# The bias product of an out projection: 128 rows and 512 columns in place of twice 64 rows and 256 columns

### What does this kernel compute?

```python
# B=4, L=512, D=256, 16 heads; context of 64 rows; 8 experts of width 1024, top 2
x = x + xattn(layernorm(x), ctx, ctx)      # ends with: out @ We + be
x = x + moe_ffn(layernorm(x))              # softmax router, top 2 of 8, gelu
```

### What was edited?

The bias product is given all 128 rows and the 512 columns of a bank: `one_r` and `be_r` grow from 64 to 128 rows, and the new rows are zero in both. One bias product for each bank reads `be_r` twice by a broadcast and opens the bank; the products of both halves accumulate on it. One memset is added at the start, and the wait for it.

```diff
-        be_r = sb("be_r", [64, D], F32R)
-        one_r = sb("one_r", [64, P], F32R)
+        be_r = sb("be_r", [P, D], F32R)
+        one_r = sb("one_r", [P, P], F32R)
...
-            a.activation(be_r[:, :], be_b[:, :], ACT.Identity).then_inc(a_be, 1)
+            a.activation(be_r[0:64, :], be_b[:, :], ACT.Identity).then_inc(a_be, 1)
...
+            v.memset(be_r[64:P, :].bitcast(F32), 0.0).then_inc(v_one, 1)
...
-                pe.wait_ge(v_one, 3)
+                pe.wait_ge(v_one, 4)
                 pe.wait_ge(v_at, KD * b + KD)
+                bias_2 = be_r[:, :].rearrange("p (a n) -> p a n", a=1).broadcast_to([P, 2, D])
                 for n in range(2):
+                    mm(bankB[n][:, :], one_r[:, :], bias_2, start=True, stop=False, skip_group_check=True)
                     for h in range(2):
                         o = slice((2 * n + h) * P, (2 * n + h + 1) * P)
                         out_ = bankB[n][:, h * D:(h + 1) * D]
-                        mm(out_, one_r[:, :], be_r[:, :], start=True, stop=False)
                         for k in range(KD):
-                            last = three(out_, at_h[:, k, o], at_l[:, k, o],
-                                         we_h[:, k, :], we_l[:, k, :], False, k == KD - 1)
+                            mm(out_, at_h[:, k, o], we_h[:, k, :], start=False, stop=False, skip_group_check=True)
+                            mm(out_, at_h[:, k, o], we_l[:, k, :], start=False, stop=False, skip_group_check=True)
+                            last = mm(out_, at_l[:, k, o], we_h[:, k, :], start=False, stop=(k == KD - 1),
+                                      skip_group_check=True)
                     last.then_inc(p_proj, 1)
```

### What did one profiled run look like?

One profiled execution on the slowest core, in us unless ns is written; L12 is line 12 of the kernel. 1 busy time (PEld: TensorE's weight loads), 2 busy tenths in 40 slices (PEclk: granted clock), 3 DMA queues, 4 the chain that ended last, 5 costly groups with the idle time before them and its releaser, 6 DMA issues.

```text
span 419.6 us, 9018 instructions
## 1 busy us (share of the span) xinstructions
PE 384.8 (92%) x2235; PEld 311.9 (74%) x2236; DVE 239.8 (57%) x690; ACT 195.7 (47%) x357; POOL 164.1 (39%) x253
## 2 busy tenths in 40 slices
PE   8889898989998889898999999999999999999960
PEld 6666675666666569896888888888888888888850
DVE  4584876899799767762327637373823643332320
ACT  3445425335434346334447747474734744443420
POOL 2324021211302121146464664555465464546441
PEclk9999999999999999999999999999999999999995
DMA  8912010400311111543227656464732222222121
GB/s 269 335 65 100 0 52 0 153 32 21 91 62 51 53 52 52 170 122 55 50 40 208 167 139 161 120 178 105 206 71 38 38 40 49 36 40 38 38 38 13
DMA packets 26388, 37.22 MB, mean 89 GB/s; under 512 B 4704, under 2 KB 17440, under 8 KB 26368
## 3 DMA queue, kind: packets, MB, share of 16 engines
q1 hardware_dynamic: 19312, 26.98, 19.3%
q0 software_dynamic: 7056, 9.99, 14.9%
HBM read 27.18 MB, written 9.79 MB: 88 GB/s over the span
## 4 chain that ended last, share of the span: by engine, by line
PE 71%; DVE 10%; DMA 5%; SPq 4%; ACT 3%; issue 3%; POOL 2%; POOLq 0%; DVEq 0%; ACTq 0%
PE bankC L1573 14%; PE bankC L1219 9%; PE bankC L1221 9%; PE bankC L1220 9%; PE bankC L1574 7%; PE bankB L1551 6%; PE bankA L1313 2%; DMA out<-xn,se 2%; PE bankA L1543 2%; PE bankB L1219 2%; PE bankB L1314 1%; DVE nmax L790 1%; PE bankC L1301 1%; DMA raw<-down 1%; DVE at_l L821 1%
## 5 line engine op out<-in xcount | busy, mean ns | idle before, releaser
L1573 PE MATMUL bankC<-dn_w,qk_h 128*128 x256 | 94.4, 407 | 1.2 <-DVE qk_l L1154 1.2
L1574 PE MATMUL bankC<-dn_w,qk_l 128*128 x256 | 71.9, 281 | 0.0
L460 POOL DMA_INDIRECT out<-x2T,idx_s x32 | 51.5, 1610 | 18.5 <-issue 18.5
L1573 PEld LDWEIGHTS bankC<-dn_w,qk_h 128*128 128x128 f32 x256 | 48.2, 188 | 11.6 <-issue 1.4
L1219 PE MATMUL bankC<-up_w,xnT_h 128*128 (+1 forms) x128 | 53.1, 415 | 1.0 <-DVE xnT_l L1148 1.0
L1161 DVE SCALAR_TENSOR_TENSOR x2T<-bankC,gate,x2T 128x256 f32<-128x256 f32 x32 | 15.4, 483 | 61.8 <-ACT x2T L682 45.5
L1221 PE MATMUL bankC<-up_w,xnT_l 128*128 (+1 forms) x128 | 50.7, 396 | 0.0
L1220 PE MATMUL bankC<-up_w,xnT_h 128*128 (+1 forms) x128 | 50.6, 395 | 0.0
L1574 PEld LDWEIGHTS bankC<-dn_w,qk_l 128*128 128x128 f32 x256 | 48.2, 188 | 0.0
L677 ACT ACTIVATE raw<-bankC 128x512 f32<-128x512 f32 x64 | 38.4, 599 | 20.3 <-PE bankC L1221 20.3
L450 POOL DMA_INDIRECT xr<-rows,idx_g x35 | 38.5, 1100 | 19.3 <-issue 19.3
(11 more groups left out here) (258 smaller groups left out, 819.0 us busy)
## 6 DMA issues: line engine op xcount, KB each, us to landing
xall<-up SPq DMA_DIRECT2D x24, 256.0 KB
xall<-down SPq DMA_DIRECT2D x24, 256.0 KB
rows<-xr SPq DMA_DIRECT2D x4, 528.0 KB
raw<-up SPq DMA_DIRECT2D x4, 512.0 KB, 4.6
raw<-down SPq DMA_DIRECT2D x4, 512.0 KB, 5.3
out<-xall SPq DMA_DIRECT2D x4, 512.0 KB, 2.8
xall<-x SPq DMA_DIRECT2D x1, 1536.0 KB, 9.6
cst<-const SPq DMA_DIRECT2D x1, 640.0 KB, 8.1
```

What stands on the lines that cost most here:

```text
L460: g.indirect_dma_start(out, bass.IndirectOffsetOnAxis(idx_s[:, n:n + 1], 0), y[n], None, bounds_check=T + P - 1, compute_op=ALU.add).then_ ...
L1573: mm(bankC[:, 2, :], hT_h[:, o], wd, start=(m == 0), stop=False)
L1574: last = mm(bankC[:, 2, 0:D], hT_l[:, o], wd[:, 0:D], start=False, stop=(m == KF - 1))
```

### How long did it take before?

| | before |
|---|---|
| time, median of 3 runs | 421.69 us |
| span of the profiled execution | 419.6 us |
| PE (TensorE matmul) busy | 384.8 us, 92%, 2235 instructions |
| DVE (VectorE) busy | 239.8 us, 57%, 690 instructions |
| ACT (ScalarE) busy | 195.7 us, 47%, 357 instructions |
| chain that ended last | PE 71%, DVE 10%, DMA 5%, SPq 4%, ACT 3% |

### What happened to the run time?

About level: a run takes 0.44% less time than it did.

| | before | after |
|---|---|---|
| time, median | 421.69 us (22 runs, 420.09 to 424.86) | 420.51 us (22 runs, 417.34 to 422.39) |
| ratio to the kernel before, 95% interval | | 0.9956 [0.9939, 0.9973] |
| span of the profiled execution | 419.6 us | 420.6 us |
| mean granted TensorE clock of it | 0.987 | 0.979 |
| PE busy | 384.8 us, 2235 instructions | 385.4 us, 2227 instructions |

What follows compares the result with a forecast made beforehand. TensorE was taken to pace the out projection; two of four batches pay 2 x 1.6 = 3.2 us, perhaps 0.1 less for VectorE's norm, so 421.7 - 3.1 = 418.6 us, range 416.9 to 420.3.

Steps and rivals of the forecast that it cites:

- What a bias product costs: In the out projection on TensorE, one 64-row bias product costs about 0.52 us, the excess put down to the change of shape.
- What a batch saves: In the out projection, a bank goes from 2 x 0.52 to 0.24 us, a batch from 2.08 to 0.48, 1.6 less.
- Which batches pay: Of four out projections, only those of batches 0 and 3 are on the path: 2 x 1.6 = 3.2 us.
- The end gains nothing: In batches 1 and 2, VectorE's backlog means residual and norm start no earlier, so the shorter projection gains nothing.
- moves forward as a whole: The expert phase after the projections is the same work and starts earlier: 421.7 - 3.1 = 418.6 us.
- only the number of bias products counts: Rival for the out projection: the step between shapes costs nothing, a bank saves 0.52 us, time about 419.6 us.
- all four batches pay: Rival for the out projection: the middle batches also shorten the time, giving 415.5 us.
- the expert weight loads, which start earlier, do harm: Rival: loads starting 1.6 us earlier slow the early experts' scatter and gathers by more than is gained, 422.7 us.

### Why was the prediction right in its mechanism and 1.2 us too high in its gain?

- **What a bias product costs.** The forecast said that a bias product over 64 rows among products of 128 rows costs 0.52 us, most of it by the step between shapes. With four products of 256 columns as before but over 128 rows, each took 0.12 us and the kernel was as fast as with the whole change (420.27 us, ratio 0.9957 against 0.9956). With 512 columns over 64 rows, a product still cost 0.62 us against 0.24 us over 128 rows. The rows are the cause: the excess is 0.40 us at 256 columns and 0.38 us at 512. The Trainium skill, on the page TensorEngine Tiling (Array Packing), under Key Properties, says that "Changing tiling mode (not just tile) drains the TensorE"; the same page, under Available Configurations, lists 64 rows as another mode than 128. The traces fit that, with 0.4 us for a product of the other mode and back.
- **What a batch saves.** Forecast 1.6 us, measured 1.37 us, in the first batch and in the last (4.74 to 3.37 us for a projection in both). The term that was too large is the first bias product of a batch. It was counted at 0.52 us like the others, but TensorE waits 0.93 us ahead of it, and the step into the other shape lies in that wait. Before it cost (53.06 - 52.56) - 0.12 = 0.38 us, and the new one costs 0.31 us.
- **Which batches pay.** Forecast: the first and the last alone. Right. With the new product in the two middle batches alone the ratio was 0.9992 [0.9962, 1.0021]; in the first and last alone it was 0.9907 [0.9875, 0.9939]. So the gain of work is 2 x 1.37 = 2.7 us. It shows whole in the runs with the highest mean clocks: the changed kernel had 417.3, 417.5 and 418.2 us in its three at 0.989 and 0.990, the kernel before a median of 420.25 us in its thirteen at 0.991, 2.7 us more. No trace was kept of these runs, so that the clock fell in none of them is inferred.
- **"The end gains nothing" in the middle batches, and the rest "moves forward as a whole".** This is the step that failed. The forecast took the middle batches to add nothing and the granted clock to stay as it was, at a cost of zero and without a reason. VectorE sets the pace of the middle batches, TensorE's 1.4 us saved in each is taken up there (one wait of 0.16 us for the slot products became four, 0.57 us in all), and the granted clock of the changed kernel is lower over its runs. In the changed kernel the mean clock over the runs was 0.983 against 0.985 to 0.986 before. From its runs at 0.990 (417.5 us) to those at 0.978 and 0.979 (median 421.3 us) lie 3.8 us over 0.0115 of clock, 3.3 us for 0.01. So the 0.0026 that it lost against the 0.9855 of before (from the 87 runs beside the experiments) is an estimated 0.9 us, and 2.7 - 0.9 = 1.8 us, close to the measured 1.9 us. It is rough: the mean clock holds the tail too, where half clock costs nothing, and the difference of 0.0026 is itself known to no better than about 0.002. The traces give a second price: each of the three falls in the changed kernel's profile cost 1.3 to 1.6 us, so 0.9 us is some 0.6 falls more for each run. Of those three falls only the one near 99 us lies in the middle batches.
- **How far that is shown.** The strongest pair differs in the middle batches alone. With the bias products ahead of the wait and the weight products reordered in all four batches the kernel took 421.33 us (ratio 0.9993 [0.9971, 1.0016], mean clock 0.972); in the first and last alone it took 417.18 us (0.9904 [0.9867, 0.9941], 0.988). So it is shown for those kernels that the faster middle batches cost 3.8 us, by the clock. Whether the shorter work or its new order does it is not separated by that pair. For the change itself the signs are weaker. The kernels with 128 rows in the middle batches had mean clocks of 0.983 (the change), 0.982 (128 rows and 256 columns) and 0.982 (the change in the middle batches alone, 0.984 without its two slowest runs); those that kept the old projection there had 0.987 and 0.988, in six runs each, and products of zeros in the waits brought 0.986 and 0.987. One kernel doesn't fit closely: with 512 columns over 64 rows the middle batches were shortened by 0.8 us, and the mean clock was 0.985, as before. In which run and at which place the clock falls varies in all kernels, that before too. The Trainium skill, on the page TensorE: Matmul & The Clock Gate, under What's actually happening, calls half rate the default, with "activity releases the throttle". The falls near 99 and 133 us, behind rows of waits, agree with that; that near 27 us came behind a wait of 2.02 us, and the kernel before had waited 1.98 us at that place without a fall.
- **The rivals.** That only the number of bias products counts (419.6 us) is refuted: four products over 128 rows did as well as two. That all four batches pay (415.5 us) is refuted by the 0.9992 of the middle batches alone. That the expert weight loads, which start earlier, do harm (422.7 us) has nothing for it: from the first down product of the experts to TensorE's end it is 240.3 us in the trace of the kernel before and 240.1 us with four bias products over 128 rows, which had no fall there.
- **What is luck.** In the middle of the forecast range the time would have been 418.6 us; by the ratio it is 419.8 us, in the range with 0.5 us to spare, because the clock took back about a third of the gain and not more. Nothing in the forecast spoke of the clock.

The main cause of the outcome is the 2 x 1.37 us that TensorE's projection lost in the first and last batch; the main cause of the miss is the clock, an estimated 0.9 us, beside 2 x 0.23 us by which a batch was counted too high.

### What carries over to other kernels?

Keep a matmul that stands among others of 128 rows at 128 rows, with zero rows, even where half of them would do: the other shape cost 0.4 us for each here. Where another engine sets the pace, don't shorten TensorE's work for nothing: here the granted clock was lower where that was done (0.972 against 0.988 in the clearest pair), and the price falls on the next stretch, which is TensorE's own. Before comparing two traces by their ends, compare where their clock falls and how long they wait in the start-up, not only their mean clock. And judge a change of one per cent or less by many runs.

### What was unexpected of the hardware?

- The time goes in steps with the mean granted clock, up to 1.6 us a step: the runs of the change step from 417.5 us (0.990) to 419.1 (0.985 and 0.986), 420.6 (0.981 to 0.983) and 421.3 us (0.978 and 0.979), and those of the kernel before from 420.25 us (0.991) to 421.7 (0.985 to 0.987) and 423.2 us (0.981 to 0.983). That would fit the number of falls, at 1.3 to 1.6 us for each in the traces, but it isn't all of it: the profiled run of the kernel before had no fall ahead of its tail, and yet it stood in the second group, at 0.987 and 421.5 us. It had waited 1.06 us for a transfer near 15 us, where the profiles of six other kernels show no wait, and its tail was long. Part of the noise is the start-up.
- Adding 22 products of zeros (8 in the middle batches, 14 elsewhere) took 2.2 us off the changed kernel's median (1.3 us by the ratios, with intervals that overlap), and nothing off that of the kernel before.
